# Graph layer with attention and experts: queries, keys and values projected beside the edge gathers

**Profiler page.** One profiled execution on the slowest core, in us unless ns is written; L12 is line 12 of the kernel. 1 busy time (PEld: TensorE's weight loads), 2 busy tenths in 40 slices (PEclk: granted clock), 3 DMA queues, 4 the chain that ended last, 5 costly groups with the idle time before them and its releaser, 6 DMA issues. The chain is left out here.

```text
span 2737.3 us, 52049 instructions
## 1 busy us (share of the span) xinstructions
PE 2224.4 (81%) x11230; PEld 1790.0 (65%) x11231; DVE 1858.0 (68%) x5267; ACT 1446.0 (53%) x4414; POOL 1743.1 (64%) x1762
## 2 busy tenths in 40 slices
PE   3777888888888888888888887888888884469998
PEld 2776667656666666676666665666666662469997
DVE  6757766777776666666677767776666667965656
ACT  2345455565556666666555555555555552245553
POOL 4326677777777777777777777777777775522220
PEclk8887889898888988888888989898887887569999
DMA  4333333333333333333444444443333332010001
GB/s 118 122 109 107 96 98 106 108 107 107 107 107 107 103 108 106 104 107 104 110 122 118 118 123 118 118 117 107 103 108 105 107 103 44 0 39 15 28 14 41
DMA packets 124203, 259.19 MB, mean 95 GB/s; under 512 B 34168, under 2 KB 71489, under 8 KB 124130
## 3 DMA queue, kind: packets, MB, share of 16 engines
q0 software_dynamic: 78192, 220.24, 29.6%
q1 hardware_dynamic: 39682, 35.15, 4.1%
q10 hardware_dynamic: 6256, 2.90, 0.4%
HBM read 238.77 MB, written 21.01 MB: 95 GB/s over the span
## 5 line engine op out<-in xcount | busy, mean ns | idle before, releaser
L724 POOL DMA_INDIRECT ed_rows<-xl_dram,ed_idx x1616 | 1544.9, 956 | 559.2 <-issue 456.6
L1125 PE MATMUL bank<-ed_rows,ed_hot 128*128 128x264 f32 x3232 | 1133.5, 478 | 315.9 <-DVE acc L977 314.2
L1125 PEld LDWEIGHTS bank<-ed_rows,ed_hot 128*128 128x128 f32 x3232 | 635.0, 225 | 523.2 <-DVE acc L977 386.4
L977 DVE TENSOR_TENSOR acc<-acc,bank 128x264 f32 x1616 | 690.5, 427 | 212.5 <-PE bank L1125 172.1
L971 DVE TENSOR_TENSOR ed_rows<-ed_rows,bank 128x512 f32<-128x512 f32 x808 | 551.6, 683 | 362.3 <-issue 317.2
L779 ACT COPY ed_hotT<-bank 128x512 f32<-128x512 f32 x404 | 236.7, 586 | 789.1 <-PE bank L1108 787.3
L1115 PEld LDWEIGHTS bank<-node_logit,ed_hotT 128*128 128x128 f32 x3232 | 473.6, 220 | 130.7 <-issue 114.8
L792 ACT ACTIVATE ed_apart<-iota_row,dst_loc 128x128 f32<-128x128 f32 x1616 | 516.3, 393 | 0.3
L1115 PE MATMUL bank<-node_logit,ed_hotT 128*128 x3232 | 480.1, 282 | 5.2
L1108 PE MATMUL bank<-ident,ed_hot 128*128 128x128 f32 x1616 | 298.0, 317 | 3.4 <-ACT ed_hot L796 3.4
L1108 PEld LDWEIGHTS bank<-ident,ed_hot 128*128 128x128 f32 x1616 | 247.2, 167 | 74.3 <-issue 24.6
(11 more groups left out here) (243 smaller groups left out, 1718.4 us busy)
## 6 DMA issues: line engine op xcount, KB each, us to landing
ed_rows<-xl_dram,ed_idx POOLq DMA_INDIRECT x1616
ed_base<-base_dram SPq DMA_DIRECT2D x24, 256.0 KB
xl_dram<-acc SPq DMA_DIRECT2D x6, 924.0 KB
base_dram<-xin SPq DMA_DIRECT2D x6, 896.0 KB, 6.4
out<-ex_res SPq DMA_DIRECT2D x6, 896.0 KB
xin<-in_x SPq DMA_DIRECT2D x4, 896.0 KB, 5.1
xin<-in_x ACTq DMA_DIRECT2D x2, 896.0 KB, 9.4
ex_w_in<-in_L_ffn_W SPq DMA_DIRECT2D x2, 512.0 KB, 4.0
```

The lines of the kernel that those rows point to most:

```text
L724: nc.gpsimd.indirect_dma_start(out=rows[:, m, :], out_offset=None, in_=xl_dram, in_offset=bass.IndirectOffsetOnAxis(ap=idx[:, m:m + 1], ax ...
L977: V.tensor_tensor(into, into, bank[m % 2][:, 0:ROW], ALU.add).then_inc(s_added, 1)
L1125: nc.tensor.matmul(bank[m % 2][:, 0:ROW], hot[:, u, m, :], rows[:, 4 * u + m, :], start=True, stop=True).then_inc(s_sum, 1)
```

**Starting point.**

- time, median of 3 runs (lowest to highest): 2736.13 us (2731.56 to 2737.07)
- profiled execution: its own time; span of its trace: 2739.11 us; 2737.3 us
- busy over the span: TensorE, its weight loads, VectorE, ScalarE, GpSimd: 81%, 65%, 68%, 53%, 64%
- mean granted TensorE clock, share of full speed: 0.85
- GpSimd gathers in the edge phase (L724): 1,616 of 956 ns; 559.2 us idle before them, 456.6 us of it "issue"
- end of `combine`, begin of `experts`: about 2418 us
- Gelu table load; the two scalings of the second weights on ScalarE (L1621), between the first Gelus: 1.28 us; 1.15 and 1.18 us

**Reference program.**

```python
xn = layernorm(x)                                   # no gain
gnn = graph_attention(xn, src, dst)                 # xl = xn @ W; weights exp(leaky(a_src[src] + a_dst[dst]))
                                                    # + self loops, softmax by target; layernorm, gamma, beta
q, k, v = split(rmsnorm(xn, g_pre) @ w_qkv)         # 4 heads of 32
mix = rmsnorm((softmax(q) @ (softmax_over_nodes(k).T @ v)) @ w_out + b_out, g_out) + xn
x = x + gnn + mix
# feed-forward on layernorm(x): the 2 of 8 experts chosen once, for all rows
y = layernorm(x)
h = gelu(y @ W1[e] + b1[e]);  out = sum_e w_e * (h @ W2[e] + b2[e])
return x + layernorm(out + y) * gamma + beta
```

**Modification.**

- Projection: only the 272 columns of W are computed, in a flat program over 49 tiles with a ring of four transposed tiles and four output banks; the weights are split into `w_xl` and `w_qk`. The row statistics (scale, shift, norm) stay in SBUF. GpSimd does nothing here, and no base goes to DRAM.
- Edge phase: 25 new side turns ("rows"), ahead of the key turns, load two tiles of x, normalize them on ScalarE, transpose, split, and multiply them by `w_qk`. The seven "query maxima" turns go into the key turns. In "rest", x is loaded again, ScalarE computes x + xn from scale and shift, and VectorE adds that and beta (two additions in place of one). Some small buffers are shared, and `hotT` has two parts in place of four. Idle turns at the end: 4 in place of 22.
- Experts: the second weights are scaled and split before the first unit, the Gelu table is loaded by a small instruction there, and the transposes of the second half block come behind the first units.

```diff
-                w_part = sp("w_part", [P, 2, 2, QKV0 + 3 * MHID], F32R)
-                beta = sp("beta", [P, 1, D])
+                w_xl = sp("w_xl", [P, 2, 2, QKV0], F32R)
                 xin = sp("xin", [P, 2, SUP, D])
-                mv = sp("mv", [P, 2, SUP, 2])
+                mv = sp("mv", [P, T, 2])
...
-            link(nc.vector.tensor_copy(w_part[:, 0, :, :], w[:]))
-            nc.vector.tensor_tensor(w_part[:, 1, :, :], w[:], w_part[:, 0, :, :].bitcast(F32), ALU.subtract)
-
-            dve.wait_ge(s_x, 16 * 3)
+            for parts, columns in ((w_xl, slice(0, QKV0)), (w_qk, slice(QKV0, QKV0 + 3 * MHID))):
+                link(nc.vector.tensor_copy(parts[:, 0, :, :], w[:, :, columns]))
+                nc.vector.tensor_tensor(parts[:, 1, :, :], w[:, :, columns], parts[:, 0, :, :].bitcast(F32), ALU.subtract)
...
-        @block.gpsimd
-        def _(pool):
-            def body(i, b, rows):
-                s = i * 2 + b
-                pool.wait_ge(s_xn, s + 1)
-                pool.sem_inc(s_fence, 1)
-                nc.gpsimd.tensor_tensor(flat(xin[:, b, :, :]), flat(xin[:, b, :, :]), flat(xn[:, b, :, :]),
-                                        ALU.add).then_inc(s_sum, 1)
-                pool.wait_ge(s_sum, s + 1)
-                pool.sem_inc(s_fence, 1)
-                nc.gpsimd.tensor_tensor(xin[:, b, :, :], xin[:, b, :, :], beta[:].to_broadcast([P, SUP, D]), ALU.add
-                                        ).then_inc(s_base, 1)
-            supers(pool, body)
...
+            def low(t):
+                dve.wait_ge(s_high, t + 1)
+                V.tensor_tensor(flat(xnT[:, t % RING, LOW, :, :]), turned(t),
+                                flat(xnT[:, t % RING, HIGH, :, :]).bitcast(F32), ALU.subtract).then_inc(s_low, 1)
+
+            variance(0)
+            scale(0)
+            normalize(0, 0, SUP).then_inc(s_xn, 1)
+            V.memset(qkv[:, :, 3 * MHID:], 1.0)
+            for t in range(AHEAD):
+                low(t)
+            for t in range(T):
+                s, g = t // SUP, t % SUP
+                if t + AHEAD < T:
+                    low(t + AHEAD)
+                if s + 1 < NS:
                     if g == 0:
-
-                        variance_of(*n, not (isinstance(i, int) and b == 1), first)
-                    if g == 1:
-                        link(variance_of(*n, True, rest), s)
-                    if g == 2:
-                        variance(*n, s)
-                    if g == 3:
-                        scales(*n, s)
-                        normalize(n[1], first)
-                    if g == 4:
-                        normalize(n[1], rest).then_inc(s_xn, 1)
-                    if g == 5:
-                        norms(*n, s)
-            supers(dve, body)
+                        arrived(s + 1)
+                        statistics(s + 1, 0, 4)
+                    elif g == 1:
+                        link(statistics(s + 1, 4, SUP))
+                    elif g == 2:
+                        moments(s + 1)
+                        variance(s + 1)
+                    elif g == 3:
+                        scale(s + 1)
+                        normalize(s + 1, 0, 3)
+                    elif g == 4:
+                        normalize(s + 1, 3, SUP).then_inc(s_xn, 1)
+                elif g == 0:
+                    V.tensor_scalar(row_again[:], row_scale[:], 1.0, None, ALU.add)
+                    V.scalar_tensor_tensor(out=row_shift[:], in0=mv[:, :, 0], scalar=-1.0, in1=row_scale[:], op0=ALU.mult,
+                                           op1=ALU.mult)
+                    link(V.scalar_tensor_tensor(out=rnorm[:], in0=mv[:, :, 1], scalar=float(D), in1=row_scale[:],
+                                                op0=ALU.mult, op1=ALU.mult))
+                    V.tensor_tensor(rnorm[:], rnorm[:], row_scale[:], ALU.mult).then_inc(s_sq, 1)
+                elif g == 4:
+                    dve.wait_ge(s_norm, 1)
+                    link(V.tensor_scalar(rnorm[:], rnorm[:], 1e-12, None, ALU.max))
+                    link(V.reciprocal(rnorm[:], rnorm[:]))
+                    link(V.tensor_scalar(rnorm[:], rnorm[:], float(D) ** 0.5, None, ALU.mult))
...
+            for t in range(AHEAD):
+                transposes(t)
+            for t in range(T):
+                if t + AHEAD < T:
+                    transposes(t + AHEAD)
+                pe.wait_ge(s_low, t + 1)
+                if t >= OUTS:
+                    pe.wait_ge(s_xl, t - OUTS + 1)
+                for k in range(2):
+                    for m, (xp, wp) in enumerate(PARTS):
+                        last = nc.tensor.matmul(product(t), xnT[:, t % RING, xp, k, :], w_xl[:, wp, k, :],
+                                                start=(k == 0 and m == 0), stop=(k == 1 and m == 2))
+                last.then_inc(s_mm, 1)
...
+            def high(t):
+                act.wait_ge(s_tp, t + 1)
+                nc.scalar.copy(flat(xnT[:, t % RING, HIGH, :, :]), turned(t)).then_inc(s_high, 1)
+
+            deviations(0)
+            for t in range(AHEAD):
+                high(t)
+            for t in range(T):
+                s, g = t // SUP, t % SUP
+                if t + AHEAD < T:
+                    high(t + AHEAD)
+                if g == 3 and s + 1 < NS:
+                    deviations(s + 1)
+                if g == 3 and s + 1 == NS:
+                    act.wait_ge(s_sq, 1)
+                    nc.scalar.activation(rnorm[:], rnorm[:], ACT.Sqrt).then_inc(s_norm, 1)
+                act.wait_ge(s_mm, t + 1)
+                nc.scalar.copy(acc[:, t, :], product(t)[:, 0:ROW])
+                nc.scalar.copy(node_logit[:, t, 0:H], product(t)[:, ROW:QKV0]).then_inc(s_xl, 1)
...
-        for kind, turns in (("self loops", 1), ("more self loops", 1), ("last self loops", 1), ("key parts", 1), ("more key parts", 1), ("key maximum", 1), ("keys", NS - 1), ("last keys", 1), ("query maxima", NS), ("queries", NS), ("context", 1),
+        for kind, turns in (("self loops", 1), ("more self loops", 1), ("last self loops", 1), ("first rows", 1), ("rows", TWOS - 1), ("last rows", 1),
+                            ("key parts", 1), ("more key parts", 1), ("key maximum", 1), ("keys", NS - 1), ("last keys", 1), ("queries", NS), ("context", 1),
                             ("mix", TWOS), ("last mix", 1), ("norms", 1), ("rest", TWOS), ("last rest", 1)):
...
-            with sp.Fori(0, TWOS) as j:
-                sp.wait_ge(s_radd, j + 1)
-                sp.dma_start(base[:], base_dram[ds(j * (2 * P), 2 * P), :].rearrange("(g p) d -> p g d", p=P)
+
+            def load(j):
+                sp.dma_start(base[:], x[ds(j * (2 * P), 2 * P), :].rearrange("(g p) d -> p g d", p=P)
                              ).then_inc(s_base, 16)
-            sp.wait_ge(s_radd, TWOS + 1)
-            sp.dma_start(base[0:LAST, 0, :], base_dram[(T - 1) * P:N, :]).then_inc(s_base, 16)
+
+            for taken in (s_xt, s_normed):
+                if taken is s_normed:
+                    sp.wait_ge(s_mread, TWOS + 2)
+                load(0)
+                with sp.Fori(1, TWOS) as j:
+                    sp.wait_ge(taken, j)
+                    load(j)
+                sp.wait_ge(taken, TWOS)
+                sp.dma_start(base[0:LAST, 0, :], x[(T - 1) * P:N, :]).then_inc(s_base, 16)
...
+            def attention_row(t, products, signal, count):
+                act.wait_ge(signal, count)
+                nc.scalar.activation(qkv[:, ds(t, 1), 0:3 * MHID].rearrange("p a d -> p (a d)"), products[:, 0:3 * MHID],
+                                     ACT.Copy, scale=rnorm[:, ds(t, 1)]).then_inc(s_qkv, 1)
+
+            def attention_rows(kind, j, n, u):
+                if u == 0:
+                    if kind != "first rows":
+                        attention_row(j * 2 - 1, bank[6], s_qb, j)
+                    act.wait_ge(s_base, j * 16 + 16)
+                    for g in range(n):
+                        done = nc.scalar.activation(base[:, g, :], base[:, g, :], ACT.Identity,
+                                                    bias=row_shift[:, ds(j * 2 + g, 1)],
+                                                    scale=row_scale[:, ds(j * 2 + g, 1)])
+                    done.then_inc(s_row, 1)
+                elif u == 1:
+                    act.wait_ge(s_xt, j + 1)
+                    nc.scalar.copy(xnT[:, HIGH, 0:n, :, :].rearrange("p g k d -> p (g k d)"), bank[6][:, 0:n * D]
+                                   ).then_inc(s_xhigh, 1)
+                elif u == 3:
+                    attention_row(j * 2, bank[7], s_qa, j + 1)
...
+                elif kind in ("rest", "last rest") and u == 1:
+                    j, n = (j, 2) if kind == "rest" else (TWOS, 1)
+                    act.wait_ge(s_base, j * 16 + 16 * (TWOS + 2))
+                    act.wait_ge(s_radd, j + 1)
+                    for g in range(n):
```

(191 more changed lines are left out.)

192 lines of the change are left out of this document (63 added, 129 removed).

**Effect.** The kernel now needs 3.5% less time.

| | before | after |
|---|---|---|
| median (lowest to highest) | 2733.85 us (2729.42 to 2737.07) | 2641.86 us (2634.54 to 2647.11) |
| ratio, 95% interval | | 0.965 (0.9623 to 0.9677) |
| profiled execution: its own time, span | 2739.11, 2737.3 us | 2634.54, 2632.6 us |
| mean granted TensorE clock | 0.85 | 0.89 |

The kernel is 92 us faster.

A forecast was written before the change was run, and what follows sets the result against it. The prediction took TensorE products and VectorE operations slowed beside GpSimd to hold the projection, and GpSimd's gathers the edge phase. From 2736 us, -66 projection, +20 edge phase and -3 experts gave 2687 us, between 2660 and 2722.

The forecast's parts named there:

- Projection, forecast -66 us: Projection: without query, key and value products and GpSimd's additions, 76 us in all for tile results instead of 141.6, 66 saved.
- 1.55: Projection: us per tile, from about 0.95 products and 0.4 transposes on TensorE, 1.3 on VectorE, with some waiting.
- the sum: Whole kernel: 2736 - 66 (projection) + 20 (edge phase) - 3 (experts) = 2687 us.
- Edge phase, forecast +20 us: Edge phase: 25 turns get four transposes and twelve 384-column products; most fits beside the gathers, 20 us added with heavier key turns.
- 0.8 us a turn: Edge phase: charge for about 3.5 us of new TensorE work in a 20.5 us turn, plus hand-offs between three engines.
- little room under it: Edge phase: GpSimd's gathers, 79 to 80 in 100 us, are the limit, with only little room for added work.
- Experts, forecast -3 us: Experts: splitting the second weights and loading the Gelu table before the first unit frees about 3 us.
- The strongest way to the other side: Edge phase: TensorE, already 87 us busy in 100, limits the 25 turns; 88 us more, 2755 us; a slower kernel had 0.06.

**Why the prediction was right on the projection and wrong on the edge phase.**

**Main cause of the gain: the edge phase starts 74 to 79 us earlier, and what was moved into it costs nothing there.** In the pair of profiles the first addition into `acc` starts at 138.4 in place of 217.8 us, 79.4 us earlier. Two variants of the changed kernel with the same projection had it at 144.2 and 142.5 us. So the projection gives 76 us on the average of the three, of the 92 between the medians; the experts give 4 to 5 more, and the edge phase itself 12.5 by the means of the profiles.

**Projection, forecast -66 us, measured -74 to -79.** The prediction had TensorE's products for queries, keys and values and two slow VectorE operations beside GpSimd's additions as what holds a tile. Both reasons hold and were isolated. With only GpSimd's two residual additions left out of the old kernel, the edge phase began 44.6 us earlier: two VectorE operations on 128x7 values, 3.86 and 2.95 us on average while GpSimd added, take 0.17 us without it. With only the products for queries, keys and values left out (384 of 656 columns), it began 23.1 us earlier. With both out, 64.8 us earlier. Neither would have done alone: without the additions TensorE became the limit at 2.07 us a tile, busy 93.4 of 95.5 us, and without the products it waited for VectorE 46 us out of 100. The size was short by 8 to 13 us. A tile takes 1.45 us in the profile of the changed kernel where 1.55 was taken, but 1.57 and 1.52 us in its two variants, so that the estimate for a tile was good and the 1.45 lies at the fast end. What the sum had left out lies at the ends of the stage: 5 to 6 us come before the first tile, which now waits for neither the norms nor GpSimd, and 2 us behind the last. Beside the two removals, 9 to 15 us come from the rest of the rewrite, which the sum had not priced on its own.

**Edge phase, forecast +20 us: this step failed.** The prediction had read rightly that GpSimd's gathers are the limit: 79 to 80 of them were issued in 100 us whatever else the turn carried. (The turns with key products that it compared carry 14 more products each, 70 in five turns, and not seven, which makes its case stronger.) But then it charged the added work 0.8 us a turn, for a limit with "little room under it", where the trace of the old kernel showed TensorE busy 83 to 88 us in 100. The measured rows turns take 19.97 us with twelve products in each; with two of them 20.02 us, with twenty-four 19.95 us. The 22 turns without side work of the old kernel took 20.3 to 20.5 us. So the charge was zero, and the room at least twice what was used: a further 12 products in a turn, 294 in all, left the kernel at ratio 0.9661 to before against 0.965. The busy share misled for two reasons. At the lower granted clock the same work shows a longer busy time: the 22 idle turns of before had 17.5 us of busy TensorE in a turn at clock 0.83, the rows turns, with the products added, 17.8 us at 0.99. And TensorE waited 2.0 us of each turn for VectorE's additions; with the products doubled, only 0.4 us, without the turn getting longer. How much of the room each of the two gave was not separated.

What holds the turn is GpSimd. 16 gathers of 0.947 us busy with 0.293 us of "issue" between them are 19.84 us, and most turns of the rows stretch take 20.0 us. This is read from the traces; a kernel with fewer gathers wasn't tried.

**The edge phase even got a little shorter.** From first to last addition it took 2057.0, 2066.6 and 2064.1 us in the profiles of the three kernels with the change (as it is, with two row products, with double ones), and 2068.6 to 2080.8 us in five with the old edge phase, one of them with filler products in its idle turns: 12.5 us between the means. The profile of after alone would have said 19.4. Five to eleven us of it are plain: 25 turns of 20.0 us stand where 18 idle ones of 20.3 to 20.5 and seven query turns of about 20.2 stood. The mix turns give another 4 to 12 us (19.96 to 20.21 us against 20.36 to 20.45, with the same instructions) and the rest turns, with one addition more, take back 2 to 8. Why the mix turns are shorter stays open. Within a stretch, turns with a lower granted clock are longer: of the rows turns with two products, the three with a clock under 0.80 took 21.5 us on average, the twelve above 0.95 19.5. Part of that evens out: the turns right after those three took 20.1, 18.9 and 18.5 us. And 22 idle turns lifted from 0.83 to 0.96 by filler products left the kernel's time at 0.9995 (0.9975 to 1.0015) of before. So the clock as the cause of the shorter edge phase is argued, and not shown.

**Experts, forecast -3 us, measured -5.4.** The other profiles give the stage 312.2 to 314.8 us with the old experts and 308.0 to 309.0 with the new, 4 to 5 us less. The mechanism, the second weights and the Gelu table made ready before the first unit, fits: TensorE's wait of 3.6 us for the low part of the second weights is gone. The transposes of the second half block, which stood ahead of the first units, moved behind them; that wasn't in the sum. This part wasn't run alone, and the other 1.8 us are not traced to one wait.

**The strongest way to the other side** was TensorE as the limit of the new turns, 3.5 us more in each and 2755 us. It is refuted by the doubled products.

Together: of the 45 us between 2687 and 2642 some 10 come from the projection (13 by the one pair of profiles), 2 from the experts, and about 30 from the edge phase, where 20 us more were forecast and 12.5 us less came (7 where it is what the medians leave, 19 by the one pair of profiles).

**What to carry to other kernels.**

When a loop is held by one engine's queue, count the room of the others in the loop's own time and not from their busy share: a slowed clock and absorbed waits both inflate it. Work moved out of a stage where it is on the path into such a loop can cost nothing, as it did here, and doubling that work in one run shows whether the room is there. Look for small operations with absurd durations: two of 7 values a partition held up a whole stage because of what another engine did beside them. And before a few us are put down to a cause, look at the same stretch in other executions: the same projection took between 69.5 and 75.2 us for its tiles.

**What the runs showed of the hardware.**

The timeline of the kernel before (start us, us) shows what the slow VectorE operations waited for:

```profile
62.31 4.04 POOL L427 TENSOR_TENSOR xin<-xin,pj_xn 128x1792 f32<-128x1792 f32 x1 [6.58 <-DVE pj_xn L480]
66.53 3.96 POOL L431 TENSOR_TENSOR xin<-xin,beta 128x1792 f32<-128x1792 f32 x1 [0.18 <-POOL xin L427]
```

```profile
62.96 3.42 DVE L473 TENSOR_SCALAR pj_rnorm<-pj_sumsq 128x7 f32<-128x7 f32 x1 [0.49 <-ACT pj_sumsq L560]
66.42 0.20 DVE L474 RECIPROCAL pj_rnorm<-pj_rnorm 128x7 f32<-128x7 f32 x1
66.65 3.86 DVE L475 TENSOR_SCALAR pj_rnorm<-pj_rnorm 128x7 f32<-128x7 f32 x1
```

Each of the two TENSOR_SCALAR instructions ends when the GpSimd operation beside it ends (66.38 and 66.35 us, 70.51 and 70.49 us). The reciprocal between them, which begins while GpSimd is between its two, takes its usual 0.20 us, and the subtraction that reads PSUM keeps its 0.40 to 0.43 us in all 49 tiles. The Trainium skill, "SBUF — State Buffer", section "Who interferes with whom", has it that VectorE and GpSimd share a pair of ports as an exclusive lock, that a `tensor_scalar` in a two-port mode needs it, and that the loser waits for the other's whole instruction. By that page the trace agrees: 3.86 us beside the additions, 0.17 us without them.

The rows turns take 20.0 us each with 2, 12 or 24 products in them, while their granted clock goes from 0.93 over 0.99 to 1.00; the idle turns have 0.83 without and 0.96 with filler. But the work alone doesn't fix the clock. These are the tile results of the same projection in three executions: the changed kernel, the variant with two row products and the one with doubled products.

```profile
50.00:119.50 69.50, 52.30 (x380) 48.87 (x378) 51.36 (x190) 35.78 (x150) 0.00 (x0) 0.98 0.45 144
50.10:125.30 75.20, 58.82 (x380) 56.42 (x379) 51.56 (x190) 35.90 (x150) 0.00 (x0) 0.84 0.42 133
50.50:123.50 73.00, 56.75 (x380) 54.19 (x378) 51.49 (x190) 35.78 (x149) 0.00 (x0) 0.87 0.43 137
```

With the clock at 0.98, 0.84 and 0.87 TensorE was busy 52.3, 58.8 and 56.8 us, and the stretch took 69.5, 75.2 and 73.0 us. What set the clock in each is not shown.
